# Context attentions of a four-layer network: next scores before the turn of the probabilities, their copy between two maxima

### What does this kernel compute?

```python
# layer 0 (mask hides keys; keys serve as values as well)
q = (x @ q2W).reshape(b, l, 16, 16); k = (ctx @ w2W).reshape(b, 257, 16, 16)
s = jnp.einsum('bldn,bmdn->blmn', q, k)
s = jnp.where(mask, -1000000000.0, s) / math.sqrt(16)
w = jax.nn.softmax(s, axis=2)
x = jnp.einsum('blmn,bmdn->bldn', w, k)
# layer 1 (bias by the distance of query and key; values of their own)
q = x_q @ w_q
k, v = jnp.split(x_kv @ w_kv, 2, axis=-1)
logits = jnp.einsum('bhqd,bhkd->bhqk', q, k) * SCALE + bias
out = jnp.einsum('bhqk,bhkd->bhqd', jax.nn.softmax(logits, axis=-1), v)
```

### What was edited?

TensorE makes the scores of b+1 ahead of the turn of b. In the masked loop the scores therefore wait for the exponentials of b, which read the same banks. In the biased loop the values of b+2 go ahead of the keys of b+2. VectorE takes the first half of the maxima of b+1, then copies its half of the turned probabilities of b, then takes the second half.

```diff
--- before.py
+++ after.py
@@ -1231,6 +1231,8 @@
                 pe.wait_ge(k_ready, START + b + 1)
                 if masked:
                     pe.wait_ge(hid_in[j], of_parity(b, j, 64))
+                    if not isinstance(b, int) or b >= 1:
+                        pe.wait_ge(exped, START + b)
                 elif not isinstance(b, int) or b >= 1:
                     pe.wait_ge(summed, START + 2 * b)
                 for c in range(KC):
@@ -1272,15 +1274,15 @@
                 ins.then_inc(result_ready, 1)
 
             def batch(b, j, ahead):
-                turn(b, j, ahead)
                 if ahead >= 1:
                     scores(b + 1, 1 - j)
+                turn(b, j, ahead)
                 if masked and ahead >= 1:
                     values(b + 1, 1 - j)
+                elif ahead == 2:
+                    values(b + 2, j)
                 if ahead == 2:
                     keys(b + 2, j)
-                    if not masked:
-                        values(b + 2, j)
                 results(b, j)
 
             if not masked:
@@ -1364,21 +1366,19 @@
                 dve.wait_ge(k_made, START + b + 1)
                 nc.vector.tensor_copy(k_t[j][:, :, :], banks[:, 4:6, 0:M]).then_inc(k_ready, 1)
 
-            def tops(b, j):
+            def tops(b, j, h):
 
                 dve.wait_ge(scores_ready, START + b + 1)
                 if not masked and (not isinstance(b, int) or b >= 2):
                     dve.wait_ge(tailed, START + b - 1)
                     dve.wait_ge(p_turned, START + b - 1)
-                for h in range(2):
-                    two_rows = slice(2 * h, 2 * h + 2)
-                    s = banks[:, two_rows, 0:M]
-                    if not masked:
-                        nc.vector.tensor_tensor(p[j][:, two_rows, :], s, bias[:, two_rows, :], ALU.add)\
-                          .then_inc(summed, 1)
-                        dve.wait_ge(summed, START + 2 * b + h + 1)
-                        s = p[j][:, two_rows, :]
-                    nc.vector.tensor_reduce(neg[j][:, two_rows], s, AX, ALU.max, negate=True).then_inc(topped, 1)
+                two_rows = slice(2 * h, 2 * h + 2)
+                s = banks[:, two_rows, 0:M]
+                if not masked:
+                    nc.vector.tensor_tensor(p[j][:, two_rows, :], s, bias[:, two_rows, :], ALU.add).then_inc(summed, 1)
+                    dve.wait_ge(summed, START + 2 * b + h + 1)
+                    s = p[j][:, two_rows, :]
+                nc.vector.tensor_reduce(neg[j][:, two_rows], s, AX, ALU.max, negate=True).then_inc(topped, 1)
 
             def own(b, j):
 
@@ -1399,12 +1399,14 @@
                   .then_inc(turned, 1)
 
             def batch(b, j, ahead):
+                if ahead >= 1:
+                    tops(b + 1, 1 - j, 0)
                 dve.wait_ge(p_turned, START + b + 1)
                 dve.wait_ge(result_ready, START + b)
                 nc.vector.tensor_copy(pt[:, 1, :, :], banks[:, 5, :].rearrange("p (r w) -> p r w", r=4))\
                   .then_inc(pt_dve, 1)
                 if ahead >= 1:
-                    tops(b + 1, 1 - j)
+                    tops(b + 1, 1 - j, 1)
                 if ahead == 2:
                     keys(b + 2, j)
                 own(b, j)
@@ -1416,7 +1418,8 @@
                 dve.wait_ge(bias_made, START + 1)
                 nc.vector.tensor_copy(bias[:, :, :], banks[:, 0:4, 0:M]).then_inc(bias_ready, 1)
             keys(0, 0)
-            tops(0, 0)
+            tops(0, 0, 0)
+            tops(0, 0, 1)
             keys(1, 1)
             loop(dve, batch)
```

### What does the profiler show before the change?

How to read it: one execution, slowest core, us unless ns; L and a number is a source line. 1 busy time by engine, 2 the same in 40 slices (tenths; PEclk the granted TensorE clock), 3 DMA queues, 4 the chain that set the end, 5 groups by cost and what they waited for, 6 DMA issues and landing times. The chain is left out here.

```text
span 3523.3 us, 100253 instructions
## 1 busy us (share of the span) xinstructions
PE 3009.6 (85%) x41123; PEld 2139.8 (61%) x41123; DVE 1964.7 (56%) x3615; ACT 1283.2 (36%) x2421; POOL 459.3 (13%) x732
## 2 busy tenths in 40 slices
PE   7779998986689997999987859698897978887999
PEld 3357774434367785777755427363574647775887
DVE  3556665845545553788846659453432543325665
ACT  2346663121144442555524420240351432213333
POOL 2223330010000000333313420000000000000000
PEclk8889999986789998999996979798998989987999
DMA  2021113300121101111100002240001510002333
GB/s 72 2 71 52 52 49 110 106 17 15 16 73 48 48 24 48 46 45 45 45 10 15 2 15 106 73 133 9 25 1 62 164 55 2 3 2 66 114 122 101
DMA packets 125874, 181.74 MB, mean 52 GB/s; under 512 B 19666, under 2 KB 94738, under 8 KB 121490
## 3 DMA queue, kind: packets, MB, share of 16 engines
q1 hardware_dynamic: 125620, 178.02, 16.8%
HBM read 171.21 MB, written 4.68 MB: 50 GB/s over the span
## 5 line engine op out<-in xcount | busy, mean ns | idle before, releaser
L117 PE MATMUL banks<-x_high,w_high 128*128 128x512 f32 x800 | 318.6, 398 | 32.2 <-DVEq L2032 12.9
L272 POOL TENSOR_TENSOR diag<-sb_ident,rstd 128x512 f32<-128x512 f32 x68 | 70.8, 1041 | 1991.0 <-DVE rstd L309 1971.4
L117 PE MATMUL banks<-x_low,w_high 128*128 128x512 f32 x800 | 315.5, 394 | 0.0
L117 PE MATMUL banks<-x_high,w_low 128*128 128x512 f32 x800 | 315.2, 394 | 0.0
L108 DVE TENSOR_TENSOR h_low<-h,h_high 128x512 fp32r<-128x512 f32 x232 | 159.7, 692 | 187.7 <-ACT h L1958 109.7
L232 ACT ACTIVATE sq<-cen 128x1024 f32<-128x1024 f32 x68 | 71.9, 1057 | 432.5 <-DVE cen L279 432.5
L117 PEld LDWEIGHTS banks<-x_high,w_high 128*128 128x128 f32 x800 | 152.9, 191 | 74.8 <-DVE w_low L108 9.1
L117 PE MATMUL banks<-ctx_high,w_high 128*128 128x258 f32 x512 | 158.9, 310 | 36.4 <-DVE pt L1404 18.2
L117 PEld LDWEIGHTS banks<-x_high,w_low 128*128 128x128 f32 x800 | 152.5, 191 | 33.1
L117 PEld LDWEIGHTS banks<-x_low,w_high 128*128 128x128 f32 x800 | 153.0, 191 | 30.2
L1256 PE MATMUL banks<-sb_ident,p 128*128 128x128 f32 x1024 | 140.4, 281 | 32.7 <-DVE k_t L1365 17.5
(11 more groups left out here) (446 smaller groups left out, 7156.4 us busy)
## 6 DMA issues: line engine op xcount, KB each, us to landing
ctx<-in_ctx_t SPq DMA_DIRECT2D x128, 257.0 KB, 2.7
rows<-in_ctx SPq DMA_DIRECT2D x32, 1024.0 KB
gate<-scratch_gates SPq DMA_DIRECT2D x36, 512.0 KB, 4.2
gate<-scratch_gates SPq DMA_DIRECT2D x16, 1024.0 KB
w<-in_L_ffn_Wgu SPq DMA_DIRECT2D x36, 256.0 KB, 2.8
w<-in_L_ffn_w SPq DMA_DIRECT2D x16, 512.0 KB, 5.3
q<-in_L_ffn_up_weights SPq DMA_DIRECT2D x7, 1024.0 KB, 4.8
q<-in_L_ffn_down_weights SPq DMA_DIRECT2D x7, 1024.0 KB, 4.7
```

The lines of the kernel that those rows point to most:

```text
L117: ins = pe.matmul(to, w, x, start=(n == 0), stop=(n == last))
L272: nc.gpsimd.tensor_tensor(diag[:, t % 2, :, :], bcast(core.ident[:, :], 4), bcast(rstd[:, 4 * t:4 * t + 4], P, 2), ALU.mult).then_inc(diag ...
```

### How fast was the old version?

| | us |
|---|---|
| median of three runs (lowest, highest) | 3521.78 (3519.72, 3522.91) |
| the profiled execution's own time | 3525.05 |
| its span | 3523.3 |
| TensorE busy in the span | 3009.6 (85%) |
| VectorE busy | 1964.7 (56%) |
| ScalarE busy | 1283.2 (36%) |
| stretch 210 to 430 (masked loop): TensorE, VectorE, ScalarE busy | 208.60, 149.43, 132.65 of 220 |
| stretch 1545 to 1780 (biased loop): the same | 216.71, 190.09, 137.61 of 235 |

### What did the forecast say?

The prediction took TensorE as nearly saturated, idle only in short waits, so the wait ending last ahead of each piece counts. It summed 3522 + 29 (masked loop) - 11 (biased loop) = 3540 us, 8 times in 10 between 3524 and 3554.

### Faster or slower?

Run time went up by 0.97%.

The changed kernel takes 3552.71 us (median of four runs, 3549.97 to 3560.52) against 3520.75 us (median of four, one more than the three ahead of the prediction). These medians stand 1.0091 to 1; the ratio estimated from the runs is 1.0097, 95% interval 1.0081 to 1.0112. It is slower by about 1%.

What follows compares the result with a forecast made beforehand.

Steps and rivals of the forecast that it cites:

- The direction: Whole kernel: slower by over 0.2%, chance 0.73; within 0.2%, 0.15; faster by over 0.2%, 0.12.
- The wait of the keys for VectorE's copy of the probabilities, out of the same banks: Masked loop, between turn and keys: new TensorE wait of 0.40 to 0.55 us a batch, +29 us over 64 batches.
- The moved scores need that same copy, so this wait stays: Masked loop, start of a batch: TensorE's wait for VectorE's copy of the keys stays, no time added.
- The biased loop: Values cover the keys' wait of up to 0.34 us, half given back: 0.17 us net, 64 batches, -11 us.
- The earlier maxima bring nothing: Masked loop, VectorE's maxima moved earlier: no gain, since the exponentials don't hold TensorE.

### Why the forecast fell short

The forecast was slower by 18 us, 3540 us; measured were 32 us, 3552.71 us. The direction held, but the effect was nearly twice the forecast, and the time lies at the upper edge of the range. The main cause of the slower time is the masked loop, 5.133 us a batch before and 5.833 after, +44 us over 63 batches where +29 were forecast; with that loop alone put back to its order of before, the kernel took 3518.35 us, 0.9986 of the time before (0.9972 to 1.0001). Of the 0.70 us a batch, 0.48 are a wait that the forecast had and 0.21 one that it had put at nothing.

**The wait of the keys for VectorE's copy of the probabilities, out of the same banks: right.** It was to cost 0.40 to 0.55 us a batch, since only 0.49 us of values would stand between turn and keys. The trace shows 0.48 us. With the products that add the mask moved into that gap, and VectorE's order put back, which by itself did nothing (5.852 us), this wait went and a batch fell from 5.833 to 5.394 us.

**"The moved scores need that same copy, so this wait stays": the step that failed.** The head of a batch was to wait for VectorE's copy of the keys as before, whichever piece stood there. The producer is the same, but the wait grew from 0.27 to 0.48 us a batch, some 13 us in all. The turn (the transposition of the probabilities) asked for two semaphores, the scores ask for four (keys, padded queries, mask rows, exponentials), and TensorE's sequencer, which goes through these waits one by one, 0.1 us apart, was still at the others after the keys had come: the scores started 0.36 and 0.46 us after the copy's end in the two halves of the loop's body, where the turn took 0.16 and 0.27. With all but the keys' wait moved ahead of the preceding results they started after 0.06 and 0.17 us, and a batch took 5.535 us; the whole kernel took 3529.27 us, still 1.0025 of the time before. Before the change the scores' waits were gone through while the turn ran, where nothing hung on them.

**The biased loop: right in kind, half in size.** It was to gain 11 us by covering the wait of up to 0.34 us ahead of the keys with the values, less what the late copy of the keys would take back. It gained 5 us (5.867 to 5.786 us a batch): the wait of 0.30 us and a gap of 0.17 us at the loop's end are gone, but the scores wait 0.38 us for the copy, more than the half given back. There too the scores' other waits, two of them, are part of it: with them moved early a batch took 5.725 us.

**The earlier maxima bring nothing: right for the masked loop.** With VectorE's order alone put back there a batch took 5.852 us against 5.833.

**What the forecast left out.** The two loops add up to 44 - 5 = 39 us, more than twice the 18 that were forecast; the medians differ by 32. In the two profiled executions the time up to the first finished batch was longer by 3 us, that between the loops shorter by 4 and that behind them, in code that the change does not touch, shorter by 13 us, and the mean granted clock went from 0.908 to 0.914. So it was luck that the forecast came as near as it did. Part of such a difference comes without any change: executions of the kernel before went from 3513.61 us at a clock of 0.914 to 3530.02 at 0.909. But the code behind the loops was shorter by 4 to 10 us in the four other profiled kernels with a slower masked loop, and by 2 where that loop was put back. Whether the change has a part in that was not tried.

### What carries over to other kernels?

An order of pieces on a busy engine is also a cover for copies elsewhere: before a piece is moved, ask which copy it was hiding, and whether what is left behind the producer is as long as that copy and its signals (here 0.49 us of values behind the transposes, against a copy of 0.69 us). When a wait that ends late moves to another instruction, look at the other waits of that instruction too; those long fulfilled are best asked for earlier, ahead of work that is still running (here worth 0.30 us a batch).

### What did the hardware show that was not expected?

A wait that has long been fulfilled is not free if it is gone through after the one that comes last. In the changed kernel the waits ahead of the scores left these records on TensorE's sequencer (durations in ns, first and last start in us): the keys (L1231), the mask rows (L1233) and the exponentials (L1235), then the first weight load of the scores. In one half of the batches, behind a copy that ended at 325.24:

```profile
L1231 PEldq EVENT_SEMAPHORE  x1: 51/51/51, 325.3 to 325.3; - x1
L1233 PEldq FUSED_REGOPS  x1: 37/37/37, 325.4 to 325.4; - x1
L1235 PEldq EVENT_SEMAPHORE  x1: 51/51/51, 325.5 to 325.5; - x1
L1241 PEld LDWEIGHTS banks<-k_t,q_pad x1: 128/128/128, 325.6 to 325.6; 32*64 32x64 f32 x1
```

In the other half, behind a copy that ended at 331.06, the loop's branch (L1108) comes first, and register arithmetic stands in place of the last semaphore instruction:

```profile
L1108 PEldq COMPARE_BRANCH  x1: 208/208/208, 330.8 to 330.8; - x1
L1231 PEldq EVENT_SEMAPHORE  x1: 51/51/51, 331.2 to 331.2; - x1
L1233 PEldq FUSED_REGOPS  x1: 37/37/37, 331.3 to 331.3; - x1
L1235 PEldq ALU_OP  x1: 36/36/36, 331.4 to 331.4; - x1
```

Each record is 36 to 51 ns long, but they start 0.1 us apart, so three of them put the scores back by 0.3 us. That is what the waits moved early gave back, 0.30 us a batch: in that kernel none of the three stands between the copy's end and the scores. What the sequencer does between the records does not show. The Trainium skill's "Perfetto Trace Analysis", in "Identifying Dependency Chains", says that instructions that wait on several engines may have EventSemaphore instructions put ahead of them; the rows above agree, with 51 ns for one.
